# Sixteen sets of transposed one-hots in place of eight in the second graph layer, and one semaphore signal less per group on TensorE

### What does this kernel compute?

```python
h = (x @ W).reshape(n, 4, 64)
h_l = (a_l * h).sum(-1)
h_r = (a_r * h).sum(-1)
e = h_l[row] + h_r[col]
e = jnp.where(e > 0, e, 0.2 * e)
m = jax.ops.segment_max(e, row, num_segments=n)
ex = jnp.exp(e - m[row])
denom = jax.ops.segment_sum(ex, row, num_segments=n)
att = ex / (denom[row] + 1e-16)
out = jax.ops.segment_sum(att[:, :, None] * h[col], row, num_segments=n)
```

### Which lines change?

The transposed one-hots get a ring of sixteen sets in place of eight. It lies in `work`, where layer 0's sums were, instead of in `hq`. ACT's wait before it fills a set now names the batch four back, not two back. The two transposes of a group no longer increment `oneh_tr1`, a semaphore that no engine waited for.

```diff
-        onehT8 = hq_flat[:, 16 * GJ * P:24 * GJ * P].rearrange("p (s c n) -> p s c n", s=8, c=GJ)
+        onehT16 = work[:, 0:16 * GJ * P].rearrange("p (s c n) -> p s c n", s=16, c=GJ)
+        assert 16 * GJ * P <= NT * H
@@ ACT, layer 1
-                    if not c.first(8):
-                        act.wait_ge(s("hm_half"), 2 * batch(c).n - 2)
-                    act.copy(onehT8[:, c.slot(8), :, :], tr[r].rearrange("p (c e) -> p c e", c=GJ)).then_inc(
+                    if not c.first(16):
+                        act.wait_ge(s("hm_half"), 2 * batch(c).n - 6)
+                    act.copy(onehT16[:, c.slot(16), :, :], tr[r].rearrange("p (c e) -> p c e", c=GJ)).then_inc(
                         s("onehT1"), 1)
@@ PE, layer 1
-                    transposes(r, oneh1[:, r16, 0, :], oneh1[:, r16, 1, :], s("oneh_tr1"))
+                    for j in range(GJ):
+                        pe.transpose(tr[r][:, j * P:(j + 1) * P], oneh1[:, r16, j, :], ident[:, :])
@@
-                                            onehT8[:, (BG * e.u + g) % 8, j, :], hmx[:, e.slot(2), :, 1 + g, :],
+                                            onehT16[:, (BG * e.u + g) % 16, j, :], hmx[:, e.slot(2), :, 1 + g, :],
                                             start=True, stop=True)
```

### Where does the old version spend its time?

The page is one execution under the profiler, slowest core; times in us unless marked ns, Lnnn a source line. Parts: engine busy times, 40 slices in busy tenths (PEclk is TensorE's granted clock), DMA queues, the critical chain, the costliest instruction groups (busy, mean ns, idle before and its releaser), DMA issues.

```text
span 2759.2 us, 46196 instructions
## 1 busy us (share of the span) xinstructions
PE 2167.8 (79%) x10682; PEld 1608.5 (58%) x10683; DVE 1809.3 (66%) x4269; ACT 1490.9 (54%) x5784; POOL 1440.6 (52%) x1468
## 2 busy tenths in 40 slices
PE   0688787778785798888888988828888788888884
PEld 0356566666664676767676766615556565555552
DVE  8962222222222699999898989736776777676776
ACT  2234444444443677777777776525555555554550
POOL 5345555566556655555565653254555555455540
PEclk9999899998988899999999999968998999898996
DMA  6332222222222889899999986032222222222231
GB/s 205 121 141 105 92 102 94 99 99 104 102 88 87 302 302 308 295 309 298 302 303 302 304 295 210 32 82 57 77 76 71 78 73 79 73 76 72 74 63 47
DMA packets 153333, 413.85 MB, mean 150 GB/s; under 512 B 40848, under 2 KB 53045, under 8 KB 153282
## 3 DMA queue, kind: packets, MB, share of 16 engines
q0 software_dynamic: 79360, 301.93, 34.1%
q1 hardware_dynamic: 73922, 111.33, 12.5%
HBM read 328.69 MB, written 84.60 MB: 150 GB/s over the span
## 4 chain that ended last, share of the span: by engine, by line
PE 30%; DVE 28%; issue 17%; another core or an unknown queue 12%; DMA 4%; DVEq 3%; ACT 3%; POOL 1%; SPq 1%; ACTq 0%; POOLq 0%
PE ps L1316 12%; DVE gmx L1177 5%; PE ps L1465 4%; DVE arena L1015 3%; DVE sc L1029 3%; PE ps L1302 2%; DVE arena L1206 2%; DMA arena<-sorted_edges 2%; PE ps L1349 2%; DVE work L1038 2%; PE ps L1364 2%; DVE arena L1022 2%; PE ps L1352 2%; DVEq L313 1%
## 5 line engine op out<-in xcount | busy, mean ns | idle before, releaser
L574 POOL DMA_INDIRECT arena<-node_row,idxC x464 | 452.8, 976 | 418.4 <-DVE arena L1206 271.7
L511 POOL DMA_INDIRECT sorted_edges<-work,idxA x416 | 410.3, 986 | 298.0 <-issue 297.7
L1316 PE MATMUL ps<-w_sb,arena 128*128 128x256 f32 x1664 | 432.6, 417 | 129.1 <-DVE work L986 129.0
L986 DVE TENSOR_TENSOR work<-ps,b_bc 128x512 f32<-128x512 f32 x208 | 141.9, 690 | 499.8 <-PE ps L1316 242.7
L1316 PEld LDWEIGHTS ps<-w_sb,arena 128*128 128x128 f32 x1664 | 337.4, 209 | 219.1 <-DVE work L986 126.0
L1465 PE MATMUL ps<-arena,hq 128*128 128x260 f32 x928 | 289.6, 440 | 108.0 <-DVE work L1172 76.8
L643 ACT ACTIVATE work<-work 128x256 f32<-128x256 f32 x416 | 184.7, 499 | 261.1 <-DVE work L986 231.3
L531 POOL DMA_INDIRECT work<-node_kvx,idxB x232 | 236.1, 1018 | 169.3 <-issue 61.9
L531 POOL DMA_INDIRECT arena<-node_kvx,idxB x232 | 232.3, 1001 | 175.8 <-issue 67.4
L1177 DVE TENSOR_REDUCE gmx<-ps 128x4 f32<-128x1024 f32 x232 | 282.5, 1218 | 48.8 <-remote 28.4
L1349 PE MATMUL ps<-arena,work 128*128 128x256 f32 x928 | 254.1, 397 | 61.3 <-issue 52.1
(11 more groups left out here) (187 smaller groups left out, 4482.7 us busy)
## 6 DMA issues: line engine op xcount, KB each, us to landing
arena<-sorted_edges SPq DMA_DIRECT2D x232, 260.0 KB
arena<-in_edge_attr SPq DMA_DIRECT2D x25, 512.0 KB
node_kvx<-arena SPq DMA_DIRECT2D x24, 384.0 KB, 2.3
arena<-node_row,idxC POOLq DMA_INDIRECT x464
sorted_edges<-work,idxA POOLq DMA_INDIRECT x416
sorted_edges<-arena SPq DMA_DIRECT2D x25, 260.0 KB, 2.1
sorted_edges<-arena SPq DMA_DIRECT2D x1, 6240.0 KB, 20.2
arena<-node_kvx,idxB POOLq DMA_INDIRECT x232
```

The lines of the kernel that those rows point to most:

```text
L511: pool.indirect_dma_start(rec_dram[:, :], bass.IndirectOffsetOnAxis(ap=idxA[:, st.slot(8), c:c + 1], axis=0), recA[:, st.slot(8), c, :], N ...
L574: pool.indirect_dma_start(row1_g[:, st.slot(16), j, :], None, row1_dram[:, :], bass.IndirectOffsetOnAxis(ap=idxC[:, batch(st).slot(4), st. ...
L1316: ins = pe.matmul(ps[:, 5 + t, half * H:(half + 1) * H], hidT[:, r, m, half, t * P:(t + 1) * P], w2_sb[:, m, :], start=m == 0, stop=m == 1)
```

### What were the times without the change?

| what | value |
|---|---|
| time, median of 3 | 2454.26 us (2453.97 to 2462.91) |
| span of the profiled execution | 2759.2 us |
| PE busy in the span | 2167.8 us (79%) |
| DVE busy | 1809.3 us (66%) |
| ACT busy | 1490.9 us (54%) |
| POOL busy | 1440.6 us (52%) |
| mean granted clock of TensorE | 0.912 |

### What was expected?

PE and DVE together were taken to bound layer 1. Of at most about 30 us of PE's waits, some 15 freed and two thirds kept gave 10 us, the signal 0 to 2 us: 2443 us, range 2424 to 2459 us.

### Faster or slower?

New time over old: 0.9968, so close to no change.

The kernel with the change takes 2450.91 us (median of 12 runs, 2443.81 to 2458.42); the kernel before, timed beside it, takes 2458.70 us (12 runs, 2452.99 to 2466.37). The ratio is 0.9968, with a 95% interval of 0.9952 to 0.9983: 7.8 us less, a small gain that is clear of the uncertainty.

What follows compares the result with a forecast made beforehand.

Steps and rivals of the forecast that it cites:

- its sample: Layer 1 batch: PE ended L1453 at 2281.06, ACT copied at 2283.21, PE transposed at 2283.98 after 0.70 us idle.
- What bounds the stretch: Layer 1, some 780 us: PE and DVE bound it together, busy 169.61 and 148.41 of 200 us.
- The idle time of ACT that goes away is no gain: At L787, 145.2 us plus 71.9 us unnamed; mostly no gain, as ACT stands at L808 or the transposes instead.
- PE's waits before its transposes carry the gain: Waits of 24.5 and 8.8 us for hrT (L789): bound about 30 us, some 15 freed, 10 kept.
- Where in the batch the time is lost: After L1453, at ACT's late copy and PE's next transpose: such a batch regains about a microsecond, a normal one nothing.
- The signal: Semaphore increment taken from the second transpose: no gap of its own seen behind it, so 0 to 2 us.
- The way to the other side: ACT's lead only shifts its arrival at L808; denser PE clocks lower: about 2465 us. Slower by over 0.5%: chance 0.11.

Runs made afterwards that it cites:

- the long execution: The kernel before, unchanged, in its first profile, which gave the prediction's rows: span 2759.2 us; profiled again it spans 2454.3 and 2458.5 us.

### Why was the prediction right in its time and not in its sample?

**The main cause.** ACT's looser wait makes the kernel faster: before it copies a group's transposed one-hots it now waits for the products of the batch four back, not two back (a batch is four groups). ACT is then early enough with its copy of `hrT`, the transposed `h_r`, and PE waits less for that before its next transposes: 8.1 us in 680 us of layer 1 in place of 18.0 us. Against the kernel before, timed beside it, the whole change took 0.9967 when timed again, 0.9966 with the transposed one-hots left in `hq` and the one-hots moved to `work`, and 0.9949 with the signal kept. Moving the eight sets to `work` alone gave 0.9991, taking the signal out alone 0.9995, and the kernel before against itself 0.9992. One ratio seems to disagree: the whole change with the old wait put back took 0.9965. But its runs had more of the full clock. A straight line through 138 timed runs, of their time against their time at half clock (TensorE at 1.2 GHz in place of 2.4 GHz), takes the clock out: then that kernel is 0.2 us under the kernel before (within 1.9 us). All four timed with the old wait, the kernel before itself among them, lie 0.2 to 0.9 us under it, and the three with the looser wait 8.2 to 9.0 us. Layer 1 is shorter by 7.3 us in the mean of nine profiles, and by 8.3 to 9.1 us between profiles with equal time at half clock. The whole kernel lost 7.8 us.

**What bounds the stretch: held for PE.** The prediction named PE and DVE together. The windows of 600 us of layer 1 (busy us and instructions of PE, of its weight loads, of DVE, ACT and POOL, then clock and DMA), the kernel before (third profile, span 2458.5 us):

```profile
1700.00:2300.00 600.00, 559.16 (x3354) 384.37 (x3352) 497.78 (x1074) 383.75 (x1497) 373.93 (x374) 0.94 0.32 86
```

and the kernel with the change (second profile, span 2443.0 us):

```profile
1700.00:2300.00 600.00, 566.33 (x3378) 396.60 (x3378) 503.07 (x1077) 381.12 (x1500) 375.71 (x376) 0.93 0.32 87
```

PE has 40.8 us without work before and 33.7 us after; DVE has 102.2 us and 96.9 us, so of the two PE is much the nearer to a bound. A gain in such a stretch can only come out of these 40.8 us, or out of shorter work. That it has 24 more matmuls in the same 600 us, 0.7%, shows the gain too.

**The idle time of ACT that goes away is no gain: held.** The prediction said that ACT would stand at the exponent instead. In the kernel before (third profile), 1680 to 2360 us, ACT's waits were

```profile
ACT hq L787 <- PE ps L1453: 180.5, 53, 7.3
...
ACT ew L808 <- DVE em L1198: 24.1, 33, 0.8
```

With the change the copy's wait is gone, and the answer for the exponent's line (second profile), same stretch, is

```profile
its engine sat idle before it (us, times) until:
  DVE em L1199: 193.0, 54
```

180 us of ACT's idle time bought some 8 us.

**PE's waits before its transposes carry the gain: held; the size was in part luck.** The answers for the first transposes' line, the kernel before (third profile) in 1680 to 2360 us, weight loads and matmuls together:

```profile
L1236 PE MATMUL ps<-ident,hq x212: 272/289/422, 1681.7 to 2359.9; 128*128 128x128 f32 x106
its engine sat idle before it (us, times) until:
  issue: 33.2, 85
  ACT arena L789: 30.8, 56
```

and the kernel with the change (second profile):

```profile
L1424 PE MATMUL ps<-ident,hq x428: 272/273/422, 1681.3 to 2359.3; 128*128 128x128 f32 x143
its engine sat idle before it (us, times) until:
  issue: 19.9, 42
  ACT arena L790: 15.3, 48
```

Of the waits for hrT, 30.8 us became 15.3 us. But a weight load and its matmul wait partly in the same time. The matmuls' own waits, the kernel before:

```profile
PE ps L1465 <- DVE work L1172: 26.9, 13, 2.2
PE ps L1236 <- ACT arena L789: 18.0, 44, 0.7
```

and the kernel with the change:

```profile
PE ps L1467 <- DVE work L1173: 28.1, 13, 2.3
PE ps L1424 <- ACT arena L790: 8.1, 36, 0.3
```

So 9.9 us of waits for hrT were freed, 1.2 us of them came back as waits for DVE, and 8.7 us were kept, near the 7.8 us of the whole kernel. The prediction had bounded the gain by 30 us, counted 15 us of it freed and two thirds, 10 us, kept. Its bound was too wide: it added 24.5 us in which the weight loads were idle with no releaser named to the 8.8 us that the matmuls waited for hrT. Its 15 us freed were half as much again as the measured 9.9 us, its share kept was too small (about nine tenths of what was freed stayed in these two profiles), and that the two errors nearly cancel is luck. It forecast 2443 us from 2454 us, 11 us less, against 7.8 us measured, and the 2454 us are 4 us under the median of twelve runs.

**Where in the batch the time is lost: the step that failed.** The prediction took from one sample that ACT takes the copy up 2 us after the products have ended and holds up the very next transposes, and that a normal batch gets nothing. That late copy was a feature of the long execution: there 16 of 50 copies that had waited started over 1 us after the end of the products (1950 to 2700 us), in the two later profiles of the same kernel 1 of 106, and the median lag of these was 0.03 us. In the ordinary profile the copy starts with the end of the products, and the price is paid two groups later. ACT in order of time, the kernel before (third profile):

```profile
1991.47 0.37 ACT L787 COPY hq<-ps 128x256 f32<-128x256 f32 x1 [2.64 <-PE ps L1453]
1991.74 0.36 ACT L789 CAST arena<-ps 12x256 bf16<-12x256 f32 x1
...
1995.36 0.19 ACT L800 COPY hmx<-hl 128x4 f32 x1 [1.06 <-issue]
1995.54 0.23 ACT L808 ACTIVATE ew<-em 128x32 f32<-128x32 f32 x1
...
1997.40 0.36 ACT L789 CAST arena<-ps 12x256 bf16<-12x256 f32 x1
```

and PE in the same stretch:

```profile
1990.48 0.96 PE L1453 MATMUL ps<-hmx,hq 128*128 128x8 f32 x8
1991.29 1.12 PE L1465 MATMUL ps<-arena,hq 128*128 128x260 f32 x4
1992.25 0.29 PE L1236 MATMUL ps<-ident,hq 128*128 128x128 f32 x1
...
1996.05 1.11 PE L1465 MATMUL ps<-arena,hq 128*128 128x260 f32 x4
1997.81 0.33 PE L1236 MATMUL ps<-ident,hq 128*128 128x128 f32 x1 [0.64 <-ACT arena L789]
```

The products end at 1991.44 and ACT starts at 1991.47. The next transposes, at 1992.25, wait for nothing in this row; PE was summing. But ACT now works almost without a pause. It meets a gap of 1.06 us ("issue") at the place where the program loads the next eight tile numbers into ACT's registers (the fetch). It starts the exponent at 1995.54, though DVE had that input ready at 1994.96:

```profile
1994.78 0.18 DVE L1198 TENSOR_SCALAR em<-es 128x32 f32<-128x32 f32 x1
```

It ends the third hrT at 1997.76; PE, done with its sum at 1997.16, has stood for 0.64 us. With the change ACT has done such work ahead and comes to the exponent early. There it waits for DVE, and what is left of the loss starts there. ACT in order of time, the kernel with the change (second profile):

```profile
1987.36 0.19 ACT L801 COPY hmx<-hl 128x4 f32 x1 [1.05 <-issue]
1989.87 0.23 ACT L809 ACTIVATE ew<-em 128x32 f32<-128x32 f32 x1 [2.32 <-DVE em L1199]
...
1991.72 0.36 ACT L790 CAST arena<-ps 12x256 bf16<-12x256 f32 x1
```

and its PE:

```profile
1992.13 0.44 PE L1424 MATMUL ps<-ident,hq 128*128 128x128 f32 x2 [0.19 <-ACT arena L790]
```

The fetch is over two microseconds before the exponent may start, so its time no longer adds up with the rest; PE waits 0.19 us in place of 0.64 us.

The sample stands for the rest. The fetch comes once in eight groups, in every second batch. In 680 us of layer 1, the batches with the fetch (25 to 27 in each profile) have 10.0 to 10.8 us of PE's waits for hrT in all five profiles with the old wait, and 2.3 to 2.9 us in all four with the looser one. The batches without it have 6.7 to 7.1 us and 5.6 to 5.8 us. So most of the gain comes from the batches with the fetch. No run took the fetch itself away.

**The signal: held.** The prediction gave its removal 0 to 2 us, since no gap of its own was to be seen. By itself it gave a ratio of 0.9995 (0.9972 to 1.0019), and at equal time at half clock 0.9 us less (within 1.8 us).

**The way to the other side: did not come.** The prediction's strongest rival was that a denser PE would be granted a lower clock and end at about 2465 us, 11 us more. The mean time at half clock in layer 1 was 124.9 us over five profiles with the old wait and 128.9 us over four with the looser one, but single profiles of one kernel differ by 10 us, and one pair at 122.9 us each shows no rise. At 0.40 us for each us, 4 us would be 1.6 us. In the timed runs the means over the whole kernel were 281.7 to 295.9 us with the old wait and 288.6 to 298.0 us with the looser one, which overlap.

### What carries over to other kernels?

When a ring's wait stops an engine that isn't the bottleneck, don't count its idle time; count the waits of the bottleneck engine for what the stopped engine makes later. Here 180 us of the one were 10 us of the other. Look for the loss several steps behind the stop, where the late engine meets its own extra work (a fetch, an exponent), and take the sample from an execution whose span agrees with the timed one. Where a gain is as small as the scatter of the clock, read each timed run's granted clock beside its time: here a ratio of 0.9965 came from the clock alone.

### What did the runs show of the hardware?

The half-clock time of TensorE varies from one execution to the next by as much as the change is worth: 112.6 and 122.9 us in layer 1 of two profiles of one kernel, with lengths of 740.4 and 741.9 us, and the whole-kernel times of that kernel scatter over 20 us (2451.27 to 2471.93 us in 35 runs). Comparing the changed stretch at equal time at half clock separated the kernels more sharply, within one profile each, than the medians of twelve timed runs did. In the timed runs, 0.34 us went with each us at half clock, and with that taken out the scatter of one kernel's runs fell from 5.7 to 2.6 us. Moving the transposed one-hots, which ScalarE writes and TensorE reads for every group, to another array in SBUF made no measurable difference (0.9991, 0.9975 to 1.0007).
